# A two-way selective scan inside a twelve-stage decoder kernel: decays in SBUF, a part of the products by C on GpSimd

## The chip, the cores and the metric

The kernel runs on one core of a Trainium2 chip. The metric is the device time of one execution in microseconds (us), given as the median of several runs. The engines are TensorE (PE), VectorE (DVE), ScalarE (ACT), GpSimd (POOL) and SyncE (SP), which issues the DMAs.

## The reference, cut to what matters

The whole kernel is a decoder of four layers with three parts each on x of shape (4, 256, 128), each part followed by a residual and a layernorm. The change lies in the fourth of the twelve stages, a bidirectional Mamba block:

```python
x = _layernorm(x + _L1_attn_ref(x, ...))        # stage 4 of 12

def _mamba(x, in_w, conv_w, conv_b, xproj_w, dt_w, dt_b, A_log, D, out_w):   # x (4, 256, 128)
    xi, z = jnp.split(x @ in_w.T, 2, axis=-1)   # 256 channels each
    xc = silu(depthwise_conv(xi, conv_w, 4 taps, causal) + conv_b)
    dt, Bm, Cm = jnp.split(xc @ xproj_w.T, [8, 24], axis=-1)    # 8, 16 and 16 wide
    delta = softplus(dt @ dt_w.T + dt_b)
    A = -jnp.exp(A_log)                         # (256, 16)
    def step(h, inputs):                        # over 256 tokens, h (4, 256, 16)
        d_t, B_t, C_t, u_t = inputs
        h = h * exp(d_t[..., None] * A) + (d_t * u_t)[..., None] * B_t[:, None, :]
        return (h, einsum('bds,bs->bd', h, C_t))
    y = (scan of step) + xc * D
    return (y * silu(z)) @ out_w.T

xn = (x - mean(x)) * rsqrt(var(x) + 1e-5) * ln_g + ln_b
feat = concatenate([_mamba(xn, forward weights), flip(_mamba(flip(xn), backward weights))])
result = feat @ fus_w.T + fus_b + x
```

## The kernel before, in words

All 1024 tokens stay in SBUF. Every stage is a block of five instruction queues, one for each engine, written out by hand; semaphores (`sig[...]`) order them, and no planner is involved. `Entry` (L234) makes the layernorm of the stage before at the start of a stage: statistics, one root on ScalarE and a normalisation on VectorE. `TokenNorm` (L115) is that norm.

`two_way_mamba` (L2224) holds channels on partitions: two ways r (forward, backward), two halves h of 128 channels, 1024 tokens (four sequences of 256) along the free axis. Its parts:

- Opening. VectorE normalises x_tok, then takes statistics again of the result for the block's own norm and writes `xn`. GpSimd multiplies the taps into the input weights (`conv_w`, L2324) and makes diagonal matrices of D (`diag`, L2329). TensorE turns `xn`, makes the convolution as four accumulated products per half (`conv`, L2357), the gates (`gate`, L2370), B, C and dt (`project`), and the time steps' input (`time_steps`). ScalarE applies Silu, and abs, exp and log for softplus. VectorE finishes softplus with a series (`soft_steps`, L2500) for each way and half, and multiplies by xc (`du`).
- B and C go to HBM (`L1a_bc`) and come back row by row, broadcast to all partitions (`b_row`, `c_row`, two buffers each), issued on SP in one order.
- Scan. 64 steps k: way r, state n, half h = k % 2. GpSimd makes `dbu` = du * B row (L2338), ScalarE the decay exp(delta * A) into PSUM (`DA`, L2483), VectorE the scan from `DA` (PSUM) and `dbu` (SBUF) into `HS` (PSUM, L2545) and the product `hc` = HS * C row (L2551), and TensorE adds `hc` into y by a product with the identity (L2418). There is one `DA` and one `HS`, and two each of `dbu` and `hc`.
- Break after step 31: VectorE waits until TensorE has added the last `hc`, gates y (L2555), clears the decay's edge (L2538), and the second way starts. The end is the same and then the output product with `join` (L2425) and the sum into x_tok (L2561).

Of the kernel before, what the change touches and what calls it, by code (L numbers as in the profile page):

```python
# [20 lines left out]
P = 128  # L21
# [39 lines left out]
class Core:  # L61


    def __init__(self, ctx, nc):
# [11 lines left out]
        self.eps_cols = sb("eps_cols", [P, 2], FP32)  # L76
# [38 lines left out]
class TokenNorm:  # L115
# [48 lines left out]
def load_stage(core, x, context, ident, ident16, next_loads):  # L164
# [6 lines left out]
    with ExitStack() as ctx:  # L171
        c_tok = core.tensor(ctx, "c_tok", [P, NT, P], FP32)
        with nc.Block(no_gpsimd_drain=True) as block:
            @block.gpsimd
            def _(pool):
                for value, col in core.eps.items():
                    pool.memset(col, 4.0 * value)
                pool.wait_ge(*loaded(64))
                pool.tensor_scalar(core.minus16[:, :], core.ident16[:, :], -1.0, None, ALU.mult)
# [54 lines left out]
class Entry:  # L234
# [1988 lines left out]

def two_way_mamba(core, w):  # L2224

# [7 lines left out]
    STATES = WAYS * N  # L2233
    DTS = 2 * N
    names = ("norm_steps rooted tile_ready tile_turned norm_ready weights_scaled a_exp a_ready diag_ready conv_ready z_ready "
             "xc_ready sz_ready xp_ready xp_taken pre_ready abs_ready exp_ready log_ready soft_steps delta_ready du_ready "
             "restart da_ready dbu_ready scanned hc_ready y_added y_gated join_ready join_taken out_ready zeroed "
             "doubled").split()
    sig = {n: core.counter("mb_" + n) for n in names}
    loaded, bc_stored = core.counter("mb_loaded"), core.counter("mb_bc_stored")  # L2240
    b_loaded = [core.counter(f"mb_b_loaded{u}") for u in range(2)]
    c_loaded = [core.counter(f"mb_c_loaded{u}") for u in range(2)]
    with ExitStack() as ctx:
# [3 lines left out]
        cols = sb("cols", [P, 2 + 2 * WAYS * HALVES])  # L2247
        in_w = sb("in_w", [P, WAYS, 4 * P])
        taps = sb("taps", [P, WAYS, T, 2 * P])
# [6 lines left out]
        norm = TokenNorm(core, ctx, "mb", 1e-5, sig["norm_steps"], sig["rooted"])  # L2256
        xn = sb("xn", [P, NT, P])
        xn_feat = sb("xn_feat", [P, B, S + 2 * PAD])
        conv_w = sb("conv_w", [P, WAYS, T, 2 * P])
# [4 lines left out]
        dbu, hc = (sb(n, [P, HALVES, TOK]) for n in ("dbu", "hc"))  # L2264
# [6 lines left out]
        def col_of(r, h, n):  # L2271
            c = 2 + 2 * (HALVES * r + h) + n
            return cols[:, c:c + 1]
# [11 lines left out]

        def pre(r, h):
            return pair(2 * r + 1 - h)

        DA, HS = flat(pair(0)), flat(pair(1))
        loads = [(out_w[:, :, :], "out_w"), (fus[:, :, :], "fus"), (cols[:, :], "cols"), (in_w[:, :, :], "in_w"),  # L2290
                 (taps[:, :, :, :], "taps"), (a[:, :, :, :], "a_log"), (xp[:, :, :, :], "xp"),
                 (dt_w[DTS:DTS + R + 1, :, :], "dt_w"), (fus_b[:, :], "fus_b")]
        ALL = 16 * len(loads)

        entry = yield [(dst, w[name].partition_broadcast(P) if name in ("taps", "fus_b") else w[name], loaded)
               for dst, name in loads]
        with nc.Block(no_gpsimd_drain=True) as block:
            @block.sync
            def _(sp):
                entry.on_sync(sp)  # L2300
                for r in range(WAYS):
                    sp.wait_ge(*sig["xp_taken"](r + 1))
                    sp.dma_start(w["bc"][r], xdb[0:DTS, r, :]).then_inc(bc_stored.sem, 16)
                sp.wait_ge(*bc_stored(16 * WAYS))
                for n in range(STATES):
                    r, state, u = n // N, n % N, n % 2
                    if n >= 2:
# [7 lines left out]
            def _(pool):  # L2315
                entry.on_gpsimd(pool)
# [4 lines left out]
                pool.wait_ge(*sig["zeroed"](3))  # L2321
                pool.wait_ge(*loaded(ALL))
                for r in range(WAYS):
                    pool.tensor_tensor(conv_w[:, r, :, :], taps[:, r, :, :],  # L2324
                                       in_w[:, r, 0:2 * P].unsqueeze(1).to_broadcast([P, T, 2 * P]),
                                       ALU.mult).then_inc(sig["weights_scaled"].sem, 1)
# [4 lines left out]
                pool.wait_ge(*sig["du_ready"](WAYS * HALVES))  # L2331
                for n in range(STATES):
                    r, u = n // N, n % 2
                    pool.wait_ge(*b_loaded[u](16 * (n // 2) + 16))
                    for h in range(HALVES):
                        if n:
                            pool.wait_ge(*sig["scanned"](2 * n + h - 1))
                        pool.tensor_tensor(dbu[:, h, :], du[:, r, h, :], b_row[:, u, :], ALU.mult)\  # L2338
# [3 lines left out]
            def _(pe):  # L2342
                pe.wait_ge(*loaded(ALL))
                for r in range(WAYS):
                    for h in range(HALVES):
                        c = (HALVES * r + h) * P
                        last = pe.matmul(ps[:, 7, c:c + P], out_w[:, r, h * P:(h + 1) * P], fus[:, r, :],
                                         start=True, stop=True)
                last.then_inc(sig["join_ready"].sem, 1)
# [5 lines left out]
                pe.wait_ge(*sig["zeroed"](3))  # L2355

                def conv(r):  # L2357
                    pe.wait_ge(*sig["weights_scaled"](r + 1))
                    if r:
                        pe.wait_ge(*sig["sz_ready"](HALVES))  # L2360
                    for h in range(HALVES):
                        for n in range(2):
                            for j in range(T):
                                at = j if r == 0 else 2 * PAD - j
                                last = pe.matmul(ps[:, 4 * r + 2 * h + n, :], conv_w[:, r, j, h * P:(h + 1) * P],
                                                 xn_feat[:, 2 * n:2 * n + 2, at:at + S], start=j == 0, stop=j == T - 1)
                        last.then_inc(sig["conv_ready"].sem, 1)

                def gate(r):
                    if r:  # L2370
                        pe.wait_ge(*sig["delta_ready"](HALVES))
                    else:
                        pe.wait_ge(*sig["join_taken"](1))
                    for h in range(HALVES):
                        for n in range(2):
                            last = pe.matmul(ps[:, 4 * (1 - r) + 2 * h + n, :], in_w[:, r, (2 + h) * P:(3 + h) * P],
                                             xn_feat[:, 2 * n:2 * n + 2, PAD:PAD + S], start=True, stop=True)
                        last.then_inc(sig["z_ready"].sem, 1)

                def project(r):  # L2380
                    pe.wait_ge(*sig["xc_ready"](HALVES * (r + 1)))
                    for n in range(2):
                        for h in range(HALVES):
                            last = pe.matmul(ps[0:DTS + R, 4 * r + n, :], xp[:, r, h, :],
# [11 lines left out]
                conv(0)  # L2396
# [343 lines left out]
```

## Time and profile before

| what | us |
|---|---|
| median of 3 runs | 1490.52 (1484.38 to 1490.86) |
| the profiled execution, own time | 1485.98 |
| its span | 1484.1 |
| stage 4, from 251.04 to 606.03 | 354.99 |
| its two scan loops | 118.30 and 118.29 |

The profile describes one execution. Times count from the start of the span. "PE", "DVE", "ACT", "POOL" and "SP" are the engines, PEld is TensorE's weight load, and SPq is SyncE's DMA queue. A row of the time order gives the start and the time of an instruction (or of several merged ones, with x and their count), the engine, the line, the operation, output <- inputs, the shape, and in brackets the idle time before it and what ended it. The time shown for an instruction can include time in which it was already started and held.

### The profile page before, as it was taken

How to read it: one execution, taken by the hardware profiler on the slowest of the kernel's cores; microseconds unless marked ns; L12 is line 12 of the kernel's file. 1: busy time of each engine (PE TensorE's matmuls, PEld its weight loads, DVE VectorE, ACT ScalarE, POOL GpSimd, SP SyncE). 2: the span in 40 equal slices, each digit the busy share in tenths (PEclk: the TensorE clock that was granted, in tenths of full speed). 3: DMA queues.
4: the chain of work that ended last, by engine and by line, in shares of the span. 5: the costliest groups of instructions: out<-in, count | busy, mean ns of one | idle time of the engine just before them, and what ended most of it. 6: DMA issues, size and time to landing. Idle time of an engine off the chain costs nothing. (4 is left out here: it accounts for less than half of the span.)

```text
span 1484.1 us, 20703 instructions
## 1 busy us (share of the span) xinstructions
PE 1205.3 (81%) x7934; PEld 671.3 (45%) x7953; DVE 908.7 (61%) x1695; ACT 520.4 (35%) x827; POOL 191.6 (13%) x129
## 2 busy tenths in 40 slices
PE   5798997874555555889899982798999798998997
PEld 4344664321111111523367752345666444665664
DVE  3476567278998998355442258684456753564445
ACT  1254222362332332134343332463226643332322
POOL 0100000204665665100000001000000020000000
PEclk9599998887999999789999995799999999999999
DMA  1620112011433442340011000800110000000111
GB/s 56 128 44 18 36 39 73 5 60 71 141 141 123 141 145 87 90 88 2 1 51 42 31 8 11 160 2 28 38 40 21 32 23 2 1 2 6 38 38 31
DMA packets 61335, 77.72 MB, mean 52 GB/s; under 512 B 6371, under 2 KB 50029, under 8 KB 61110
## 3 DMA queue, kind: packets, MB, share of 16 engines
q1 hardware_dynamic: 61238, 76.40, 17.9%
q8 instruction: 64, 1.05, 0.3%
q14 instruction: 33, 0.27, 0.1%
HBM read 66.16 MB, written 10.22 MB: 51 GB/s over the span
## 5 line engine op out<-in xcount | busy, mean ns | idle before, releaser
L2418 PE MATMUL ps<-mb_hc,ident 128*128 128x512 f32 x256 | 127.0, 618 | 108.6 <-DVE mb_hc L2551 108.6
L2338 POOL TENSOR_TENSOR mb_dbu<-mb_du,mb_b_row 128x1024 f32<-128x1024 f32 x64 | 150.5, 2352 | 165.6 <-DVE ps L2545 88.2
L1180 DVE TENSOR_REDUCE sa_mx<-ps 128x4 f32<-128x1024 f32 x96 | 116.6, 1223 | 65.0 <-PE ps L994 64.4
L2545 DVE TENSOR_TENSOR_SCAN ps<-ps,mb_dbu 128x1024 f32<-128x1024 f32 x64 | 147.1, 2299 | 12.7 <-ACT ps L2483 2.6
L1433 DVE TENSOR_TENSOR ff_hid<-ff_gate,ps 128x512 f32<-128x512 f32 x104 | 71.4, 688 | 115.4 <-PE ps L1382 98.5
L1112 ACT ACTIVATE sa_probs<-ps 128x1024 f32<-128x1024 f32 x96 | 98.4, 1025 | 102.1 <-PE ps L1029 102.1
L2483 ACT ACTIVATE ps<-mb_delta,mb_a 128x1020 f32<-128x1020 f32 x64 | 71.4, 1115 | 168.4 <-DVE ps L2545 160.0
L2418 PEld LDWEIGHTS ps<-mb_hc,ident 128*128 128x128 f32 x256 | 43.4, 189 | 192.2 <-DVE mb_hc L2551 161.6
L1420 ACT ACTIVATE ff_gate<-ps 128x512 f32<-128x512 f32 x104 | 62.0, 598 | 193.3 <-PE ps L1378 193.3
L1394 PEld LDWEIGHTS ps<-ff_ring,ff_hid 128*128 128x128 f32 x832 | 100.6, 192 | 23.5 <-issue 23.5
L1378 PE MATMUL ps<-x_feat,ff_ring 128*128 128x512 f32 x208 | 108.5, 604 | 0.0
L1382 PE MATMUL ps<-x_feat,ff_ring 128*128 128x512 f32 x208 | 107.5, 599 | 0.0
L1394 PE MATMUL ps<-ff_ring,ff_hid 128*128 128x128 f32 x832 | 100.8, 275 | 0.0
L1320 DVE SCALAR_TENSOR_TENSOR x_tok<-ps,ff_wt,x_tok 128x128 f32<-128x128 f32 x280 | 75.5, 344 | 8.6 <-PE ps L1394 4.0
L2551 DVE TENSOR_TENSOR mb_hc<-ps,mb_c_row 128x1024 f32<-128x1024 f32 x64 | 78.4, 1225 | 2.2
L1320 DVE SCALAR_TENSOR_TENSOR x_tok<-ps,ne_wt,x_tok 128x128 f32<-128x128 f32 x64 | 17.3, 343 | 87.3 <-PE ps L1546 87.3
L1546 PEld LDWEIGHTS ps<-ne_ring,ne_relu 128*128 128x128 f32 x512 | 62.0, 192 | 14.8 <-issue 14.8
L1607 ACT ACTIVATE ne_relu<-ps,ne_b 128x512 f32<-128x512 f32 x64 | 44.0, 688 | 68.1 <-PE ps L1529 68.1
L1382 PEld LDWEIGHTS ps<-x_feat,ff_ring 128*128 128x128 f32 x208 | 40.1, 193 | 50.8 <-issue 50.3
L1047 PE MATMUL ps<-sa_probs,sa_blocks 128*32 128x256 f32 x768 | 62.6, 398 | 0.0
L1546 PE MATMUL ps<-ne_ring,ne_relu 128*128 128x128 f32 x512 | 62.2, 275 | 0.0
L1529 PE MATMUL ps<-ne_normed,ne_ring 128*128 128x512 f32 x128 | 61.7, 607 | 0.4 <-DVE ne_normed L1621 0.4
(343 smaller groups left out, 1893.8 us busy)
## 6 DMA issues: line engine op xcount, KB each, us to landing
mb_b_row<-L1a_bc SPq DMA_DIRECT2D x32, 512.0 KB, 4.4
mb_c_row<-L1a_bc SPq DMA_DIRECT2D x32, 512.0 KB, 3.6
ne_ring<-in_L1f_mats SPq DMA_DIRECT2D x8, 512.0 KB, 3.6
ff_ring<-in_L0f_units SPq DMA_DIRECT2D x18, 192.0 KB, 2.4
ff_ring<-in_L3f_units SPq DMA_DIRECT2D x18, 192.0 KB, 2.3
ff_ring<-in_L2f_units SPq DMA_DIRECT2D x16, 192.0 KB, 2.3
sa_rows<-L0x_copies SPq DMA_DIRECT2D x12, 192.0 KB, 4.3
sa_rows<-L1x_copies SPq DMA_DIRECT2D x12, 192.0 KB, 4.1
```

The costliest lines, as they stand in the source:

```text
L1112: act.activation(probs[:, u % 2, p, :, :, :].rearrange("p a t q -> p a (t q)"), ps[:, PS_SC:PS_SC + 2, :], ACT.Exp, scale=SCALE).then_inc( ...
L1180: dve.tensor_reduce(mx[:, u % 2, 2 * p:2 * p + 2, :].rearrange("p a t -> p (a t)"), ps[:, 2 * p:2 * p + 2, :].rearrange("p a (t k) -> p (a ...
L1320: return dve.scalar_tensor_tensor(own, product, self.wt[:, t, e:e + 1], own, ALU.mult, ALU.add)
L1378: pe.matmul(ps[:, GATE + h, :], ring[:, s, 0:P], cols, start=True, stop=True)\
L1382: pe.matmul(ps[:, UP + h, :], ring[:, s, P:2 * P], cols, start=True, stop=True)\
L1394: last = pe.matmul(ps[:, OUT + 2 * (e % 2) + h, t * P:(t + 1) * P], hid[:, n % 2, h, t * P:(t + 1) * P], ring[:, n % SLOTS, 2 * P:3 * P], ...
L1433: dve.tensor_tensor(hid[:, n % 2, h, :], gate[:, n % 2, h, :], ps[:, UP + h, :], ALU.mult)\
L1546: last = pe.matmul(ps[:, out_bank(i, h), t * P:(t + 1) * P], relu[:, n % 2, h, t * P:(t + 1) * P], ring[:, e % 2, 1, u, :], start=u == t = ...
L2338: pool.tensor_tensor(dbu[:, h, :], du[:, r, h, :], b_row[:, u, :], ALU.mult)\
L2418: last = pe.matmul(ps[:, 4 + 2 * h + n, :], core.ident[:, :], hc[:, h, n * HALF:(n + 1) * HALF], start=False, stop=k // 2 % N == N - 1)
L2545: dve.tensor_tensor_scan(way(HS, r), way(DA, r), way(dbu[:, h, :], r), 0.0, ALU.mult, ALU.add)\
L2551: dve.tensor_tensor(hc[:, h, :], HS, c_row[:, u, :], ALU.mult).then_inc(sig["hc_ready"].sem, 1)
```

## The change

It rewrites `two_way_mamba` and touches what stands around it:

- The second norm is computed from the first norm's variance in closed form (`SecondNorm`) and `xn` straight from x_tok, ahead of x_tok's own normalisation.
- The half (0, 0) of the convolution is made on VectorE from a plain projection: one multiplication and three multiply-adds by tap columns. The loads are split into three semaphores, and the order of gates, convolutions and logarithms changes.
- The two decays lie in SBUF, in the memory of `taps[1]` and `conv_w[1]`, used alternately (`DA[k % 2]`). `dbu` has four buffers instead of two.
- In steps with k % 4 == 1 ("far" steps) the scan writes `FAR` (SBUF, the memory of `xn`), and GpSimd makes the product by C.
- The output products of the first way are put between steps 40 to 47, and the rest is made half by half; the first four tiles' statistics of the next norm are taken early.

```diff
+class SecondNorm:
+    def on_scalar(self, act):
+        act.wait_ge(*self.first.steps(self.first.gathered()))
+        act.activation(self.root[:, :], self.first.mv[:, :, 1], ACT.Sqrt, scale=4.0 * (1.0 + self.first.eps),
+                       bias=self.core.eps_squared).then_inc(self.rooted.sem, 1)
...
...
-        DA, HS = flat(pair(0)), flat(pair(1))
+        DA, HS = [flat(taps[1]), flat(conv_w[1])], flat(pair(1))
+        FAR = flat(xn)
+        loads = [(cols[:, :], w["cols"], first_loaded), (in_w[:, 0, :], w["in_w"][:, 0, :], first_loaded),
+                 (taps[0][:, :, :], w["taps0"].partition_broadcast(P), taps_loaded)]
...
             @block.sync
...
+                    if n == 2:
+                        store(1)
                     if n >= 2:
                         sp.wait_ge(*sig["dbu_ready"](2 * n - 2))
                     sp.dma_start(b_row[:, u, :], w["bc"][r, state].partition_broadcast(P)).then_inc(b_loaded[u].sem, 16)
                     if n >= 2:
-                        sp.wait_ge(*sig["hc_ready"](2 * n - 2))
+                        sp.wait_ge(*sig["hc_ready"](near(2 * n - 2)))
+                        sp.wait_ge(*sig["far_ready"](far(2 * n - 2)))
                     sp.dma_start(c_row[:, u, :], w["bc"][r, N + state].partition_broadcast(P)).then_inc(c_loaded[u].sem, 16)
...
             @block.gpsimd
...
+                def far_product(m):
+                    n, h = m // 2, m % 2
+                    pool.wait_ge(*sig["scanned"](m + 1))
+                    pool.wait_ge(*c_loaded[n % 2](16 * (n // 2) + 16))
+                    if m >= 2:
+                        pool.wait_ge(*sig["y_added"](m - 1))
+                    pool.tensor_tensor(hc[:, h, :], FAR, c_row[:, n % 2, :], ALU.mult)\
+                        .then_inc(sig["far_ready"].sem, 1)
+
+                for k in range(STEPS + INPUTS):
+                    if k >= INPUTS and is_far(k - INPUTS):
+                        far_product(k - INPUTS)
+                    if k < STEPS:
+                        n, h = k // 2, k % 2
+                        pool.wait_ge(*sig["du_ready"](HALVES if k < 2 else WAYS * HALVES))
+                        pool.wait_ge(*b_loaded[n % 2](16 * (n // 2) + 16))
+                        if k >= INPUTS:
+                            pool.wait_ge(*sig["scanned"](k - INPUTS + 1))
+                        pool.tensor_tensor(dbu[:, k % INPUTS, :], du[:, n // N, h, :], b_row[:, n % 2, :], ALU.mult)\
                             .then_inc(sig["dbu_ready"].sem, 1)
...
             @block.tensor
...
+                plain(PLAIN, 0, 0).then_inc(sig["projected"].sem, 1)
+                pe.wait_ge(*sig["zeroed"](3))
+                conv(0, 1)
+                gate(0, 0)
+                pe.wait_ge(*loaded(ALL))
                 project(0)
+                gate(0, 1)
+                pe.wait_ge(*sig["conv_steps"](T))
                 time_steps(0)
-                conv(1)
+                pe.wait_ge(*sig["sz_ready"](1))
+                conv(1, 0)
+                pe.wait_ge(*sig["sz_ready"](2))
+                conv(1, 1)
                 project(1)
                 time_steps(1)
...
             @block.scalar
...
+                channels(0, 0)
+                channels(0, 1)
+                gate(0, 0)
+                take_projected(0)
+                act.wait_ge(*loaded(ALL))
+                act.activation(a[:, :, :, :], a[:, :, :, :], ACT.Exp).then_inc(sig["a_exp"].sem, 1)
+                logarithms(0)
+                gate(0, 1)
+                channels(1, 0)
+                channels(1, 1)
+                take_projected(1)
+                act.wait_ge(*sig["a_exp"](1))
+                act.mul(a[:, :, :, :], a[:, :, :, :], -1.0).then_inc(sig["a_ready"].sem, 1)
+                logarithms(1)
+                gate(1, 0)
+                gate(1, 1)
...
             @block.vector
...
+                dve.tensor_scalar(out, z, tap(T - 1), None, ALU.mult).then_inc(sig["conv_steps"].sem, 1)
+                for j in range(1, T):
+                    dve.wait_ge(*sig["conv_steps"](j))
+                    dve.scalar_tensor_tensor(out[:, :, j:], z[:, :, 0:S - j], tap(T - 1 - j), out[:, :, j:],
+                                             ALU.mult, ALU.add).then_inc(sig["conv_steps"].sem, 1)
...
                     if k:
-                        dve.wait_ge(*sig["hc_ready"](k))
-                    dve.tensor_tensor_scan(way(HS, r), way(DA, r), way(dbu[:, h, :], r), 0.0, ALU.mult, ALU.add)\
+                        dve.wait_ge(*sig["hc_ready"](near(k)))
+                    if is_far(k) and far(k):
+                        dve.wait_ge(*sig["far_ready"](far(k)))
+                    dve.tensor_tensor_scan(way(FAR if is_far(k) else HS, r), way(DA[k % 2], r),
+                                           way(dbu[:, k % INPUTS, :], r), 0.0, ALU.mult, ALU.add)\
                        .then_inc(sig["scanned"].sem, 1)
...
+                    if not is_far(k):
+                        dve.wait_ge(*sig["scanned"](k + 1))
+                        dve.wait_ge(*c_loaded[u](16 * (n // 2) + 16))
+                        if k >= 2:
+                            dve.wait_ge(*sig["y_added"](k - 1))
+                        dve.tensor_tensor(hc[:, h, :], HS, c_row[:, u, :], ALU.mult).then_inc(sig["hc_ready"].sem, 1)
+                    if k == 2 * N:
+                        dve.wait_ge(*sig["y_added"](2 * N))
                         for g in range(HALVES):
+                            gate(0, g)
```

## Rows read from the trace of the kernel before

**Rows 1.** The page's busy time of each engine, share of the span, instructions.
```profile
PE 1205.3 (81%) x7934; PEld 671.3 (45%) x7953; DVE 908.7 (61%) x1695; ACT 520.4 (35%) x827; POOL 191.6 (13%) x129
```
**Rows 2.** Busy time by stretch: opening, two loops, end; length first, granted clock behind POOL.
```profile
251.04:349.08 98.04, 65.02 (x133) 26.73 (x134) 56.90 (x97) 39.21 (x39) 12.50 (x11) 0.75 0.14 46
349.08:467.38 118.30, 64.13 (x128) 21.77 (x127) 112.74 (x64) 34.57 (x31) 76.16 (x33) 0.99 0.38 138
473.12:591.41 118.29, 63.94 (x130) 21.76 (x128) 112.73 (x64) 34.57 (x31) 70.62 (x30) 1.00 0.35 120
591.41:606.03 14.62, 11.02 (x68) 9.56 (x69) 3.73 (x5) 0.00 (x0) 0.04 (x1) 0.88 0.00 0
```
**Rows 3.** Grouped lines from 349 to 591.5: busy us, mean ns, idle before, releasers.
```profile
L2338 POOL TENSOR_TENSOR mb_dbu<-mb_du,mb_b_row 128x1024 f32<-128x1024 f32 x63 | 148.2, 2353 | 88.2 <-DVE ps L2545 88.2
L2545 DVE TENSOR_TENSOR_SCAN ps<-ps,mb_dbu 128x1024 f32<-128x1024 f32 x64 | 147.1, 2299 | 12.7 <-ACT ps L2483 2.6 <-issue 1.2 <-DVE mb_hc L2551 1.0
L2418 PE MATMUL ps<-mb_hc,ident 128*128 128x512 f32 x253 | 125.7, 619 | 108.6 <-DVE mb_hc L2551 108.6
L2551 DVE TENSOR_TENSOR mb_hc<-ps,mb_c_row 128x1024 f32<-128x1024 f32 x64 | 78.4, 1225 | 2.2
L2483 ACT ACTIVATE ps<-mb_delta,mb_a 128x1020 f32<-128x1020 f32 x63 | 70.3, 1115 | 168.3 <-DVE ps L2545 160.0 <-DVE ps L2538 8.3
```
**Rows 4.** Time order of one step of the loop, VectorE and GpSimd.
```profile
367.53 2.30 DVE L2545 TENSOR_TENSOR_SCAN ps<-ps,mb_dbu 128x1024 f32<-128x1024 f32 x1
369.86 1.23 DVE L2551 TENSOR_TENSOR mb_hc<-ps,mb_c_row 128x1024 f32<-128x1024 f32 x1
369.91 2.36 POOL L2338 TENSOR_TENSOR mb_dbu<-mb_du,mb_b_row 128x1024 f32<-128x1024 f32 x1 [1.27 <-DVE ps L2545]
```
**Rows 5.** Time order and single lines (min/median/max ns, first and last start), VectorE beside GpSimd.
```profile
1185.62 1.73 POOL L436 CAST xa_k<-xa_kT 128x512 bf16<-128x512 f32 x3 [1.80 <-ACT xa_kT L604]
1185.55 0.17 DVE L154 TENSOR_TENSOR norm_root<-norm_root,norm_var 128x8 f32<-128x8 f32 x1
1185.75 0.49 DVE L156 SCALAR_TENSOR_TENSOR norm_rstd<-norm_root,norm_rstd 128x8 f32<-128x8 f32 x1
267.36 1.21 DVE L2499 SCALAR_TENSOR_TENSOR x_tok<-x_tok,mb_fus_b 128x1024 f32<-128x1024 f32 x1
L2329 POOL TENSOR_SCALAR mb_diag<-ident,mb_cols x4: 597/602/1483, 265.8 to 267.6; 128x128 f32<-128x128 f32 x4
261.07 4.75 POOL L2324 TENSOR_TENSOR mb_conv_w<-mb_taps,mb_in_w 128x1024 f32<-128x1024 f32 x2 [6.89 <-DMA mb_fus_b<-in_L1a_fus_b]
L160 DVE TENSOR_SCALAR mb_xn<-x_tok,mb_mv,mb_rstd x8: 338/380/2378, 260.5 to 266.4; 128x128 f32<-128x128 f32 x8
```
**Rows 6.** Time order in the opening, the instructions that the steps rest on.
```profile
254.88 2.14 DVE L160 TENSOR_SCALAR x_tok<-x_tok,norm_mv,norm_rstd 128x128 f32<-128x128 f32 x8
260.45 6.39 DVE L160 TENSOR_SCALAR mb_xn<-x_tok,mb_mv,mb_rstd 128x128 f32<-128x128 f32 x8
268.24 16.02 PE L2365 MATMUL ps<-mb_xn_feat,mb_conv_w 128*128 128x512 f32 x32 [0.87 <-ACT mb_xn_feat L2441]
284.10 3.61 PE L2376 MATMUL ps<-mb_xn_feat,mb_in_w 128*128 128x512 f32 x8
299.52 0.69 DVE L2509 TENSOR_SCALAR mb_large<-mb_hc 128x1024 int32<-128x1024 f32 x1 [30.95 <-ACT mb_hc L2468]
325.88 0.69 DVE L2509 TENSOR_SCALAR mb_large<-mb_dbu 128x1024 int32<-128x1024 f32 x1 [5.81 <-ACT mb_dbu L2468]
346.42 0.06 DVE L2538 MEMSET ps<- 128x4 f32 x1
```
**Rows 7.** Time order at the end of the stage.
```profile
593.48 2.36 DVE L2555 TENSOR_TENSOR mb_sz<-ps,mb_sz 128x1024 f32<-128x1024 f32 x2 [2.08 <-PE ps L2418]
595.89 9.04 PE L2425 MATMUL ps<-mb_join,mb_sz 128*128 128x128 f32 x64 [2.45 <-DVE mb_sz L2555]
```
**Rows 8.** The page's DMA issues: KB each, us from issue to landing.
```profile
mb_b_row<-L1a_bc SPq DMA_DIRECT2D x32, 512.0 KB, 4.4
```

More of the change, by code:

```diff
@@ L2342, in _ @@
             def _(pe):
[L2343 to L2349, printed above, removed]
                 for t in range(NT):
@@ L2369, in gate @@
[L2369 to L2378, printed above, removed]
+                pe.wait_ge(*first_loaded(32))
@@ new lines, in plain, with conv @@
+                def plain(p, r, first_col):
+                    for n in range(2):
+                        last = pe.matmul(pair(p)[:, n, :], in_w[:, r, first_col:first_col + P],
+                                         xn_feat[:, 2 * n:2 * n + 2, PAD:PAD + S], start=True, stop=True)
+                    return last
+                def conv(r, h):
+                    pe.wait_ge(*sig["weights_scaled"](r + 1))
+                    weights = conv_w[r] if r == 0 else conv_w[r][:, :, h * P:(h + 1) * P]
+                    for n in range(2):
+                        for j in range(T):
+                            at = j if r == 0 else 2 * PAD - j
+                            last = pe.matmul(pair(CONV[r, h])[:, n, :], weights[:, j, :],
+                                             xn_feat[:, 2 * n:2 * n + 2, at:at + S], start=j == 0, stop=j == T - 1)
+                    last.then_inc(sig["conv_ready"].sem, 1)
@@ L2380, in project, with gate @@
+                def gate(r, h):
+                    plain(GATE[r, h], r, (2 + h) * P).then_inc(sig["z_ready"].sem, 1)
                 def project(r):
@@ L2415, in _ @@
                         h = k % 2
-                        pe.wait_ge(*sig["hc_ready"](k + 1))
+                        if is_far(k):
+                            pe.wait_ge(*sig["far_ready"](far(k + 1)))
+                        else:
+                            pe.wait_ge(*sig["hc_ready"](near(k + 1)))
                         for n in range(2):
@@ new lines, in channels, with gate @@
+                def channels(r, h):
+                    if (r, h) == (0, 0):
+                        act.wait_ge(*sig["conv_steps"](T))
+                        src = two(xc[:, 0, 0, :])
+                    else:
+                        act.wait_ge(*sig["conv_ready"](CONV_ORDER[r, h]))
+                        src = pair(CONV[r, h])
+                    act.activation(two(xc[:, r, h, :]), src, ACT.Silu, bias=col_of(r, h, CONV_B))\
+                       .then_inc(sig["xc_ready"].sem, 1)
+                def gate(r, h):
+                    act.wait_ge(*sig["z_ready"](HALVES * r + h + 1))
+                    act.activation(two(sz[:, r, h, :]), pair(GATE[r, h]), ACT.Silu).then_inc(sig["sz_ready"].sem, 1)
@@ L2641, in layout @@
             cols += [m[n][h * P:(h + 1) * P] for n in ("conv_b", "D")]
+    cols += list(ways[0]["conv_w"][:P, 0, :].T)
     d["L1a_cols"] = np.stack(cols, axis=1)
@@ L2650, in layout @@
     d["L1a_in_w"] = both(lambda m: m["in_w"].T)
-    d["L1a_taps"] = np.stack([m["conv_w"][:, 0, :].T for m in ways])
+    d["L1a_taps0"], d["L1a_taps1"] = ways[0]["conv_w"][P:, 0, :].T, ways[1]["conv_w"][:, 0, :].T
     d["L1a_a_log"] = both(lambda m: halved(m["A_log"]))
```

303 lines of the change are left out of this document (173 added, 130 removed).

## The prediction

> **What bounds the kernel now.** I read the page first: DVE 61%, PE 81% of the span, twelve stages with different limits [rows 1]. Only the fourth stage changes, so next came the busy time by stretch [rows 2]. The stage runs from 251.04 to 606.03: an opening of 98.04 us up to the first scan, two scan loops of 118.30 and 118.29 with a 5.74 us break between them (467.38 to 473.12), and an end of 14.62. In the loops DVE is busy 112.7 of 118.3. The grouped lines say with what: 64 scans of 2.299 and 64 products by C of 1.225 [rows 3]; in time order they alternate without a gap, 3.697 a step (118.30 / 32), 3.69 without the rare stalls [rows 4]. All scans together waited 2.6 us for ACT's decays [rows 3]. So DVE's own queue sets the loop; ACT, PE and GpSimd (POOL, 2.352 a product) follow it.
>
> What the reader has to see beyond that is where operands lie. The scan reads one operand from PSUM (the decays) and one from SBUF (`dbu`), the product one from PSUM (`HS`) and one from SBUF (`c_row`). Beside them a POOL product keeps its 2.36 us, and scan and product keep theirs [rows 4]. The change puts the decays into SBUF: each scan then has two SBUF inputs, while POOL works on SBUF all the time.
>
> **What rows say of two SBUF inputs beside POOL.** Four places [rows 5]. (1) POOL casts from 1185.62 (0.6 us each). The DVE instruction at 1185.55, with both inputs in SBUF, starts before it and takes 0.17; the next, at 1185.75, also 128x8 and two SBUF tensors, takes 0.49 and ends at 1186.24, as the first cast does. (2) From 267.36 to 268.57 DVE runs x_tok*2+fus_b, two SBUF inputs; POOL's `diag` products took 597 to 602 ns, but the one that started at 267.6 took 1483, so it ended some 0.5 after DVE's end. (3) While POOL makes `conv_w`, 261.07 to 265.81, two normalisations of one SBUF input (normally 0.34) take 2378 ns: each sat out a POOL product, and one slipped in between. (4) A one-PSUM-input operation shows none of this [rows 4]. I read: such an instruction and a POOL instruction that reads SBUF exclude each other over their whole length, both ways, and take turns.
>
> **The loop.** POOL's work rises from 64 to 80 products, since steps k%4==1 hand it the product by C: 80 x 2.352 = 188.2. DVE keeps 64 x 2.299 = 147.1 of scans and 48 x 1.225 of products.
> - If scans exclude POOL: 147.1 + 188.2 = 335.3 must pass in turn; DVE's products, one PSUM input, lie beside POOL's. The step is then 2.30 + 1.25 x 2.35 = 5.24 against 3.69. Running ahead by four buffers doesn't help: both engines run out of turns, not of data, and moving products to POOL makes it worse. Spans overstate what is held: the normalisation at 261.2 was let in at about 261.2 + 2.378 - 0.34 = 263.24, 2.17 after POOL's start. With 2.17 for each POOL product the sum is 147.1 + 173.6 = 320.7; with 0.2 of handing over a step on top of full spans 348. I take 328, 64 x 5.1: rows (1) and (3) show held instructions ending with the holder. Against 236.6: +91, bounds +79 to +111. (The bound if nothing is excluded is the rival below.)
> - The decays a step ahead, and POOL's inputs four ahead, are worth nothing by themselves: 2.6 us of waits in 64 steps [rows 3].
> - The far product's new wait: in PE's queue it holds the additions behind it, and DVE's product two steps on waits for these. With PE at 2.0 a step (125.7 / 64) and POOL going over to the far product at the scan's end that is 4.4 after this end, against 6.0 until DVE wants it: nothing while POOL is free, and contained in the turns where it isn't.
>
> The Trainium skill, page "SBUF — State Buffer", section "SBUF: two separate sides", says that VectorE and GpSimd share one pair of SBUF ports, and that an instruction of VectorE with two SBUF inputs and one of GpSimd that reads SBUF hold it exclusively for their whole length. The rows above agree for scalar_tensor_tensor; for a scan no row of this trace can. By the page the loop is 335 plus handing over; without it, 215.
>
> **The opening.** The first exponential that frees DVE comes at 299.52, after 30.95 us in which DVE waits [rows 6].
> - The second norm no longer needs the first's result: `xn` starts at 254.9, where x_tok's normalisation starts now, instead of 260.45, and takes 2.1 instead of 6.39, plus about 1.2 for a POOL half product (128x512) beside it: last tile at 258.2 instead of 266.8.
> - +1.4 for transpose and copy, as now (268.24 - 266.84): 259.6. Plain projection, 4 of the 8 records that take 3.6: 1.8. Half the first convolution: 8.0 of 16.02. One gate 1.8. `project` then starts at 271.2, not 287.7 (284.10 + 3.61): -16.4. Beside it DVE's four tap operations, 4 x 1.23 = 4.9 from 261.4, end at 266.4 and their Silu at 267.6, ahead of PE's half at 269.4: hidden by 2 to 3 us; without that cover they would cost their excess alone.
> - ACT takes exp right behind abs, its table already there from `a`: some 3.0 less. First exp near 280.1: -19.4.
> - DVE then has 4 x 10.27 of series (299.52 to 346.42 less the 5.81 wait [rows 6]). The second way comes from PE and ACT: conv(1,1) waits for gate(0,1), which waits behind ACT's logarithms, about 287.8; then half a convolution 8.0, a pass of ACT 1.1 [rows 3], `project` 3.6 (8 records, as the gates), a pass 1.1, half of `time_steps` 2.0, and abs, table load and exp some 3.4: 307 against DVE free at 300.7: a wait of 6.4 replaces 5.81, +0.6. The two early POOL products fall into it.
> - The first decay is made under the last series: the 2.6 us before the first scan go.
> Sum -21.4; bounds -16 (POOL and series block each other twice) to -25 (part of the 5.8 goes). The `loaded` DMAs are split; three first ones land earlier, the other eight are issued on SP 0.4 each and are wanted at 271: nothing.
>
> **Break and end.** The break keeps two gates of 1.18 and loses the wait for PE and the fresh decay: 5.74 - 2.5 = -3.2. At the end [rows 7] half the output products (64 records, 9.04 us) are made inside the loop where PE has room, and a quarter before the last gate: what follows the last product is 2.08 (PE), 1.18 (gate), 1.1 (first 4 tiles), 0.69, 0.8 for four early statistics, 0.69, about 7.1 instead of 14.62, and the next stage has four statistics fewer, 0.8: -8.3. If the slower loop (PE busy 2 of 5.1 us instead of 2 of 3.7) lets the clock fall from the 1.00 it has there [rows 2] to half, +2.
>
> **Sum.** Profiled execution 1485.98 (span 1484.1 and 1.9 around it). 1486 + 91 - 21.4 - 3.2 - 8.3 = 1544. The three runs have 1484.4 to 1490.9, median 4.5 above the profiled one; I add 2: 1546. Own range: +79 - 37 to +111 - 25, so 1528 to 1574 with the spread of runs.
>
> **Rivals.**
> - B, scans exclude nothing (faster). Then DVE has 48 x 3.69 + 16 x 2.36 = 214.9, POOL 188 hidden under it: -21.7, with -32.9 elsewhere 1431, 1433 for the median. For it: no scan with two SBUF inputs stands beside POOL in this trace, and the loop's pieces run freely now. Against: rows (1) and (2) are for the same kind of operands. Its upper bound is 1450: B rows for k+4 are issued on SP behind the wait for the C row's release, and a late one (4.4 us to land [rows 8]) delays a far product by up to 1 us, 16 times.
> - C, shared in part. A scan takes 2.30 where a product over the same elements takes 1.225, so its ports may be free every other cycle and POOL may run at half pace beside it. Per four steps 9.2 + (11.75 - 4.6) = 16.35, 4.09 a step, 262 in all: +25 - 33, 1480. It decides if POOL keeps over half its pace; below a quarter or so it is slower than now.
> - D, exclusion holds, but it only holds POOL back, never DVE. This gives the forecast's time: POOL still finds only the time outside scans, and DVE then waits for `dbu`.
>
> **How the numbers follow.** Exclusion 0.79, B 0.14, C 0.07. 0.5% (about 7 us) is what a measurement can tell from no change. Exclusion is slower by 2.5% at its lower end: slower 0.79. B and most of C are faster: 0.18; 0.03 within 0.5%. Leaving out B and the outer tails leaves about 0.8 for 1476 to 1578; exclusion's own range is 1528 to 1574. Predicted 1546.
>
> **What would show it.** Right: scans at a mean well over 2.3 (up to 4.6, waiting counted) or long DVE waits for `dbu`, POOL products over 3 us, loops of 155 to 175 each, the first scan 21 us earlier (near 327 to 328), the end near 7. Wrong: scans of 2.30 and POOL products of 2.35 side by side; loops near 108 would be B, near 130 C. An opening that starts scans after 335 would mean that the second way's chain or POOL beside the series is dearer than I priced.

## The result, and the profile after

The changed kernel takes 1563.09 us (median of four runs, 1552.51 to 1565.12; a fifth took 1559.67) against 1489.78: a ratio of 1.0484, 95% interval 1.0438 to 1.0529. It is slower by 73 us, where 56 were forecast.

**The stage by stretch.** Busy time of the changed kernel in the opening, in both loops with the break, and in the end. Columns as in [rows 2]: length, then PE, PEld, DVE, ACT, POOL, then granted clock, DMA share, GB/s.

```profile
248.37:326.96 78.59, 57.06 (x118) 23.30 (x119) 55.07 (x85) 39.49 (x40) 12.58 (x11) 0.79 0.19 61
326.96:663.28 336.32, 174.60 (x299) 70.21 (x298) 277.47 (x117) 71.10 (x62) 298.23 (x78) 0.73 0.27 92
663.28:671.21 7.93, 6.19 (x39) 4.56 (x37) 4.60 (x9) 0.00 (x0) 0.00 (x0) 1.00 0.00 0
```

The opening fell from 98.04 to 78.59 (-19.5), the end from 14.62 to 7.93 (-6.7), and both loops with the break grew from 242.33 (349.08 to 591.41) to 336.32 (+94.0). Together +67.9, in a span that grew by 66.3. A busy DVE (277 of 336) and a busy POOL (298 of 336) don't mean that they work side by side: a held instruction is counted as busy.

**The three kinds of scan and POOL's products**, single lines with min/median/max ns. Before, every scan took 2.30 and every POOL product 2.35 [rows 3].

```profile
L2698 DVE TENSOR_TENSOR_SCAN ps<-mb_taps,mb_dbu x32: 2265/4375/4490, 327.0 to 653.7; 128x1024 f32<-128x1024 f32 x32
L2698 DVE TENSOR_TENSOR_SCAN mb_xn<-mb_conv_w,mb_dbu x16: 2829/2832/3161, 330.6 to 650.9; 128x1024 f32<-128x1024 f32 x16
L2698 DVE TENSOR_TENSOR_SCAN ps<-mb_conv_w,mb_dbu x16: 2793/2905/2971, 339.2 to 657.3; 128x1024 f32<-128x1024 f32 x16
L2709 DVE TENSOR_TENSOR mb_hc<-ps,mb_c_row x48: 1223/1224/1226, 329.3 to 662.1; 128x1024 f32<-128x1024 f32 x48
L2443 POOL TENSOR_TENSOR mb_dbu<-mb_du,mb_b_row x64: 2336/4330/4398, 299.0 to 647.3; 128x1024 f32<-128x1024 f32 x64
L2431 POOL TENSOR_TENSOR mb_hc<-mb_xn,mb_c_row x16: 4246/4332/4339, 339.9 to 653.8; 128x1024 f32<-128x1024 f32 x16
```

Scans with two SBUF inputs are stretched to 2.83, 2.91 and 4.38; the products, whose one input lies in PSUM, keep 1.224 in every case. A POOL product beside a scan now shows 4.33, its own turn and a scan's, each about 2.15 to 2.17 long.

**One group of four steps in time order**, VectorE and GpSimd (with it [rows 4] may be compared).

```profile
398.55 2.83 DVE L2698 TENSOR_TENSOR_SCAN mb_xn<-mb_conv_w,mb_dbu 128x1024 f32<-128x1024 f32 x1 [0.20 <-DVE mb_hc L2709]
399.19 4.34 POOL L2443 TENSOR_TENSOR mb_dbu<-mb_du,mb_b_row 128x1024 f32<-128x1024 f32 x1
401.30 4.38 DVE L2698 TENSOR_TENSOR_SCAN ps<-mb_taps,mb_dbu 128x1024 f32<-128x1024 f32 x1
403.49 4.33 POOL L2431 TENSOR_TENSOR mb_hc<-mb_xn,mb_c_row 128x1024 f32<-128x1024 f32 x1
405.71 1.23 DVE L2709 TENSOR_TENSOR mb_hc<-ps,mb_c_row 128x1024 f32<-128x1024 f32 x1
407.07 2.91 DVE L2698 TENSOR_TENSOR_SCAN ps<-mb_conv_w,mb_dbu 128x1024 f32<-128x1024 f32 x1
407.79 4.33 POOL L2443 TENSOR_TENSOR mb_dbu<-mb_du,mb_b_row 128x1024 f32<-128x1024 f32 x1
...
411.79 1.22 DVE L2709 TENSOR_TENSOR mb_hc<-ps,mb_c_row 128x1024 f32<-128x1024 f32 x1 [1.81 <-PE ps L2537]
413.11 10.93 POOL L2443 TENSOR_TENSOR mb_dbu<-mb_du,mb_b_row 128x1024 f32<-128x1024 f32 x3 [0.99 <-DMA mb_b_row<-L1a_bc]
...
419.07 2.83 DVE L2698 TENSOR_TENSOR_SCAN mb_xn<-mb_conv_w,mb_dbu 128x1024 f32<-128x1024 f32 x1 [0.20 <-DVE mb_hc L2709]
```

Read it as turns: the scan at 398.55 ends at 401.38, the POOL product at 399.19 waits for it and ends at 403.53, the scan at 401.30 waits for that and ends at 405.68, and so on. The period is 419.07 - 398.55 = 20.52, 5.13 a step. Two gaps stand in it: DVE waits 1.81 for PE, POOL 0.99 for a B row. Not every group is like this one: five of DVE's sixteen waits for PE in this execution are about 6.1 long (see e9).

DVE's wait for PE has a second part that the prediction left out. PE idles before it can add the far product; then comes a stretch at half the granted clock (0.50, the 1.2 GHz level):

```profile
407.87 8.30 PE L2537 MATMUL ps<-mb_hc,ident 128*128 128x512 f32 x12 [7.49 <-POOL mb_hc L2431]
...
407.80:411.80 4.00, 3.93 (x5) 1.85 (x6) 2.19 (x2) 1.15 (x1) 4.00 (x2) 0.50 0.66 225
```

PE needs until 411.8 for the first four of these products, some 3.9 us where a step's four take 1.98 at full clock, and DVE, ready at 409.98, goes on at 411.79. Over both loops the granted clock fell from 0.99 and 1.00 to 0.73.

### The profile page after: what moved, and what is told of

It reads as the page before. It is cut to its first block and busy times, and to the rows that moved or that the text cites. A ratio compares the mean times of both kernels' runs of the same rounds, so it can differ in the third digit from the quotient of the medians.

```text
span 1550.4 us, 20767 instructions
## 1 busy us (share of the span) xinstructions
PE 1235.0 (80%) x7922; PEld 687.0 (44%) x7941; DVE 957.3 (62%) x1668; ACT 521.2 (34%) x827; POOL 341.9 (22%) x146
## 5 line engine op out<-in xcount | busy, mean ns | idle before, releaser
L2537 PE MATMUL ps<-mb_hc,ident 128*128 128x512 f32 x256 | 162.3, 788 | 155.6 <-POOL mb_hc L2431 122.5
L2443 POOL TENSOR_TENSOR mb_dbu<-mb_du,mb_b_row 128x1024 f32<-128x1024 f32 x64 | 234.8, 3690 | 88.0 <-DVE mb_du L2666 59.7
L2537 PEld LDWEIGHTS ps<-mb_hc,ident 128*128 128x128 f32 x256 | 60.9, 252 | 249.5 <-POOL mb_hc L2431 136.9
L2698 DVE TENSOR_TENSOR_SCAN ps<-mb_taps,mb_dbu 128x1024 f32<-128x1024 f32 x32 | 125.5, 3921 | 2.0
L2709 DVE TENSOR_TENSOR mb_hc<-ps,mb_c_row 128x1024 f32<-128x1024 f32 x48 | 58.8, 1224 | 51.7 <-PE ps L2537 50.6
L2621 ACT ACTIVATE mb_taps<-mb_delta,mb_a 128x1020 f32<-128x1020 f32 x32 | 36.7, 1147 | 160.0 <-DVE ps L2698 156.6
L2621 ACT ACTIVATE mb_conv_w<-mb_delta,mb_a 128x1020 f32<-128x1020 f32 x32 | 36.7, 1146 | 102.1 <-DVE mb_xn L2698 52.6
L2431 POOL TENSOR_TENSOR mb_hc<-mb_xn,mb_c_row 128x1024 f32<-128x1024 f32 x16 | 69.2, 4323 | 4.5 <-DVE mb_xn L2698 4.5
L1619 ACT ACTIVATE ne_relu<-ps,ne_b 128x512 f32<-128x512 f32 x64 | 44.0, 687 | 67.9 <-PE ps L1541 67.8
```

Source lines behind the costliest of these rows:

```text
L2443: pool.tensor_tensor(dbu[:, k % INPUTS, :], du[:, n // N, h, :], b_row[:, n % 2, :], ALU.mult)\
L2537: last = pe.matmul(ps[:, 4 + 2 * h + n, :], core.ident[:, :], hc[:, h, n * HALF:(n + 1) * HALF], start=False, stop=k // 2 % N == N - 1)
L2621: act.activation(by_batch(DA[k % 2])[:, :, lo:lo + S - 1], by_batch(delta[:, r, h, :])[:, :, lo:lo + S - 1], ACT.Exp, scale=a[:, r, h, sta ...
L2698: dve.tensor_tensor_scan(way(FAR if is_far(k) else HS, r), way(DA[k % 2], r), way(dbu[:, k % INPUTS, :], r), 0.0, ALU.mult, ALU.add)\
```

## The experiments

The theory: a scan with both inputs in SBUF and a POOL instruction that reads SBUF exclude each other, so a group of steps costs the sum of the times for which they hold each other off. The main rivals: such a scan is slow by itself; or the far products and the waits that came with them cost the time. "Loops" below is from the start of the first scan to the end of the last product by C, the break included.

| kernel | loops, us | time, us | ratio to before (95%) |
|---|---|---|---|
| before | 242.3 | 1486.7 to 1489.8 (medians) | |
| changed | 336.3 | 1563.09 | 1.0484 (1.0438 to 1.0529) |
| e1, changed, no far products | 275.5 | 1494.19 | 1.0045 (1.0027 to 1.0064) |
| e2, before, decay in SBUF | 302.0 | 1545.23 | 1.0376 (1.0343 to 1.0409) |
| e3, changed, decays in PSUM | 243.1 | 1465.72 | 0.9845 (0.9808 to 0.9882) |
| e4, changed, POOL only writes | 254.3 | 1474.89 (one run) | |
| e5, changed, three B rows | 311.5 | 1528.71 | 1.0290 (1.0271 to 1.0310) |
| e6, e3 and three B rows | 222.7 | 1444.81 | 0.9715 (0.9697 to 0.9733) |
| e7, e6 and every third product | 216.8 | 1439.73 | 0.9681 (0.9666 to 0.9695) |
| e8, e3, no far products | 239.6 | 1461.86 | 0.9832 (0.9814 to 0.9850) |

**e1: no far products.**

```diff
     def is_far(k):
-        return k % EVERY == 1
+        return False
...
     def far(steps):
-        return (steps + EVERY - 2) // EVERY
+        return 0
```

> The changed kernel with every product by C back on VectorE; decays stay in SBUF. Exclusion (a scan with two SBUF inputs and a GpSimd product take turns): GpSimd has 64 instead of 80 products, a step needs one scan and one product, 2.15 + 2.17 = 4.3 to 4.4 us instead of 5.13, so both loops together fall from 336 to about 280 and the time to about 1507. Rival (the scans are slow by themselves when both inputs lie in SBUF, or the new waits cost it): 16 products of 1.3 us come back onto VectorE and the time rises by about 21 to 1584.

Measured: 1494.19, loops 275.5. Giving 16 products of 1.22 back to the engine that was thought to be the bound made the kernel 69 us faster, where 56 were expected and the rival said 21 slower. The loops fell by 60.8, and from one profiled execution to the other the gain is 57 (1552.51 to 1495.77); the rest is that the changed kernel's other executions lie above its profiled one. VectorE's rows, then GpSimd's:

```profile
404.02 1.22 DVE L2708 TENSOR_TENSOR mb_hc<-ps,mb_c_row 128x1024 f32<-128x1024 f32 x1
405.37 2.91 DVE L2697 TENSOR_TENSOR_SCAN ps<-mb_conv_w,mb_dbu 128x1024 f32<-128x1024 f32 x1
408.32 1.22 DVE L2708 TENSOR_TENSOR mb_hc<-ps,mb_c_row 128x1024 f32<-128x1024 f32 x1
...
397.49 12.94 POOL L2442 TENSOR_TENSOR mb_dbu<-mb_du,mb_b_row 128x1024 f32<-128x1024 f32 x3
```

A step is 4.30 (408.32 - 404.02), one scan's turn and one product's: 12.94 / 3 = 4.31 for POOL.

**e2: only the place of the decay, in the kernel before.** The second edit holds the clearing of the decay's edge until GpSimd has read the taps, whose memory the decay now takes; it acts ahead of the loops.

```diff
-        DA, HS = flat(pair(0)), flat(pair(1))
+        DA, HS = flat(taps[:, 0, :, :]), flat(pair(1))
...
+                        dve.wait_ge(*sig["weights_scaled"](WAYS))
```

> The kernel before with one edit: the decay is written to SBUF (memory of the taps) instead of PSUM. Exclusion: the step goes from 3.70 to about 4.35, +0.65 x 64 = +42, 1532; scans are shown at well over 2.3 us. Rival (operands' place doesn't matter): 1490, scans at 2.30. If scans read SBUF more slowly even alone, the first scan, beside which GpSimd also works, doesn't tell, but scans after GpSimd's last product do: 2.30 under exclusion.

Measured: 1545.23. Moving the decay costs 58 us, more than the 42 expected. The time order of VectorE and GpSimd says why:

```profile
397.81 1.22 DVE L2552 TENSOR_TENSOR mb_hc<-ps,mb_c_row 128x1024 f32<-128x1024 f32 x1
...
402.40 1.22 DVE L2552 TENSOR_TENSOR mb_hc<-ps,mb_c_row 128x1024 f32<-128x1024 f32 x1
402.51 2.35 POOL L2338 TENSOR_TENSOR mb_dbu<-mb_du,mb_b_row 128x1024 f32<-128x1024 f32 x1 [2.30 <-DVE ps L2546]
403.76 3.26 DVE L2546 TENSOR_TENSOR_SCAN ps<-mb_taps,mb_dbu 128x1024 f32<-128x1024 f32 x1
407.06 1.22 DVE L2552 TENSOR_TENSOR mb_hc<-ps,mb_c_row 128x1024 f32<-128x1024 f32 x1
...
644.41 2.36 POOL L2338 TENSOR_TENSOR mb_dbu<-mb_du,mb_b_row 128x1024 f32<-128x1024 f32 x1 [2.24 <-DVE ps L2546]
...
650.32 2.30 DVE L2546 TENSOR_TENSOR_SCAN ps<-mb_taps,mb_dbu 128x1024 f32<-128x1024 f32 x1
```

With two `dbu` buffers POOL may start only once a scan has ended, and starts 0.14 later (402.51). Its product keeps its 2.35, though a scan is waiting from 403.76 on, and this scan ends at 407.02, 2.16 after the product's end at 404.86. So the two take turns; they don't run beside each other at a lower pace, which was rival C. The steps are 4.59 and 4.66 (397.81, 402.40, 407.06), 4.63 in the mean, against 4.30 in e1, where POOL's next product is already issued and waits behind the scan. Running ahead is worth 0.33 a step under exclusion; the forecast had it at nothing.

The last scan, at 650.32, stands behind POOL's last product and takes 2.30 with the same two SBUF inputs. In e1 the last two scans (601.18 and 604.87) do too. Such a scan is not slow by itself.

**e3: the decays in PSUM, still a step ahead.** Two pairs of banks take turns as decay and state. After a far step the decay of the next step goes to the other pair, whose state has already been read. ScalarE clears the edge columns; all output products stand at the end.

```diff
-        DA, HS = [flat(taps[1]), flat(conv_w[1])], flat(pair(1))
+        X = [0]
+        for k in range(1, STEPS):
+            X.append(1 - X[k - 1] if is_far(k - 1) else X[k - 1])
+        DA, HS = [flat(pair(x)) for x in X], [flat(pair(1 - x)) for x in X]
...
+                    if k and is_far(k - 1):
+                        act.wait_ge(*sig["hc_ready"](near(k - 1)))
...
+                    elif k:
+                        act.wait_ge(*sig["scanned"](k))
```

> The changed kernel with decays in PSUM: two pairs of banks take turns as decay and state, changing after each far step, so the decay is still a step ahead where VectorE has no product, and no scan has two SBUF inputs. All output products come at the end. Exclusion: scans 2.30, GpSimd products 2.35, 13.4 us per four steps, loops 215 to 225 instead of 336, end 3 to 4 us longer: 1445 to 1455. Rival (far products, four inputs ahead and their waits are what costs): no great change from 1563. Late B rows may add up to 1 us per four steps.

Measured: 1465.72, 97 below the changed kernel with all its far products still on POOL, and 11 above the expectation. The scans are back, and so are POOL's products (single lines):

```profile
L2712 DVE TENSOR_TENSOR_SCAN ps<-ps,mb_dbu x48: 2290/2298/2299, 329.4 to 569.0; 128x1024 f32<-128x1024 f32 x48
L2712 DVE TENSOR_TENSOR_SCAN mb_xn<-ps,mb_dbu x16: 2278/2290/2291, 333.1 to 562.8; 128x1024 f32<-128x1024 f32 x16
```

A scan that writes SBUF (the second row) is not held either: it is the second SBUF input that matters. But the loops are 243.1, not 215 to 225. Three of the waits (who waited, on whom, us in total, times, longest):

```profile
PE ps L2552 <- POOL mb_hc L2440: 64.5, 15, 6.6
...
POOL mb_dbu L2452 <- DMA mb_b_row<-L1a_bc: 52.4, 20, 4.6
...
DVE mb_hc L2720 <- PE ps L2552: 24.5, 14, 4.0
```

This is a chain: a late B row holds POOL, POOL's far product stands behind it in the queue, PE waits for that, and VectorE's next product waits for PE. That the B row starts it is tested in e6.

**e4: GpSimd writes and reads nothing.** From step 4 on `dbu` is filled with a constant.

```diff
-                        pool.tensor_tensor(dbu[:, k % INPUTS, :], du[:, n // N, h, :], b_row[:, n % 2, :], ALU.mult)\
...
+                            made = pool.memset(dbu[:, k % INPUTS, :], 0.25)
```

> The changed kernel; from step 4 on GpSimd fills dbu with a constant (it writes SBUF and reads nothing) instead of the product du * B row. Left out: that product. If only GpSimd instructions that read SBUF exclude a scan, the scans beside the fills take 2.3 and only those beside a far product are held, 240 us for the loops, 1465. If any GpSimd instruction excludes a scan, scans are held by the rest of a fill (each about 1 us) and their mean is near 2.8 to 3, loops 250 or more.

Measured, one run: 1474.89. VectorE's and GpSimd's rows:

```profile
400.87 4.02 POOL L2431 TENSOR_TENSOR mb_hc<-mb_xn,mb_c_row 128x1024 f32<-128x1024 f32 x1
...
404.14 2.91 DVE L2702 TENSOR_TENSOR_SCAN ps<-mb_conv_w,mb_dbu 128x1024 f32<-128x1024 f32 x1
...
409.83 2.30 DVE L2702 TENSOR_TENSOR_SCAN ps<-mb_taps,mb_dbu 128x1024 f32<-128x1024 f32 x1
410.26 1.84 POOL L2447 MEMSET mb_dbu<- 128x1024 f32 x2 [4.48 <-issue]
```

The two fills from 410.26 to 412.10 lie wholly inside a scan with two SBUF inputs; the scan takes 2.30 and the two fills 1.84 together. The remaining far product (400.87) still holds the scan at 404.14 and is held itself. So these scans are not slow by themselves, and a POOL instruction that only writes doesn't exclude them. The loops of 254.3 are longer than the 240 expected and by themselves would fit the other case (250 or more). The scans decide: two of the three kinds have a median of 2.29, and the kind that stands beside the far product has 2.90. The late B rows, 43.0 us of POOL's waits, are the likely rest; no run separates them here.

The Trainium skill, page "SBUF — State Buffer", section "SBUF: two separate sides", limits the rule for two SBUF inputs to GpSimd instructions that read SBUF. The trace agrees: 2.30 beside fills, 2.91 beside a product.

**e5: three B row buffers in the changed kernel**, each row issued a state earlier, ahead of the C row's wait on SP.

```diff
+                load_b(0)
                 for n in range(STATES):
+                    if n + 1 < STATES:
+                        load_b(n + 1)
```

> The changed kernel with three B row buffers instead of two, each B row issued one state earlier on SP, ahead of the wait for the C row. In the changed kernel GpSimd waited 28.3 us for B rows while every turn of the ports counts. If that wait is lost time, the loops fall by up to 28 us, period 19.5 instead of 20.5 per four steps (16 us): 1545 to 1550. If it overlaps VectorE's scans (the turns are limited by something else), the time stays at 1563 (profile 1550).

Measured: 1528.71, loops 311.5, 25 shorter. The time fell by more than the 13 to 18 expected: 24 from one profiled execution to the other (1552.51 to 1528.51), 34 by the medians. VectorE's wait for PE fell as well, from 50.6 to 32.6. POOL no longer waits for B rows:

```profile
396.86 4.34 POOL L2438 TENSOR_TENSOR mb_hc<-mb_xn,mb_c_row 128x1024 f32<-128x1024 f32 x1
401.15 15.23 POOL L2450 TENSOR_TENSOR mb_dbu<-mb_du,mb_b_row 128x1024 f32<-128x1024 f32 x4
416.35 4.34 POOL L2438 TENSOR_TENSOR mb_hc<-mb_xn,mb_c_row 128x1024 f32<-128x1024 f32 x1
```

The period is 416.35 - 396.86 = 19.49. Four scans of 2.15 and five products of 2.17 make 19.45: this kernel runs at the exclusion's own limit, with nothing between the turns, though VectorE still waits for PE. The period of 20.52 in the changed kernel is this one and POOL's wait of 0.99.

**e6: e3 with three B rows.**

> Decays in PSUM in turns (as e3) and three B row buffers. In e3 the period was 14.5 to 15 us per four steps instead of 13.4, with GpSimd waiting 3 us for a B row just ahead of the far product and VectorE then 1 to 1.8 us for TensorE. If the B row is the cause, the period falls to 13.5, loops 239 to about 217: 1445. If TensorE's falling clock after its 4 us of idling is the cause, it stays near 1465.

Measured: 1444.81, loops 222.7. The B rows were the cause in e3; VectorE's period is 414.72 - 401.16 = 13.56, against the 13.4 of the sum without exclusion. TensorE's clock didn't start it, then, but was a link behind it: in e3 PE idled 4.34 before a far product at 400.12 and then took 8.09 for twelve products, where three steps' twelve take 5.94 at full clock; over the loops the granted clock was 0.84 in e3 and is 0.92 here. The loops are 5.7 over the expected 217, most of it in two longer groups at the break:

```profile
401.16 2.29 DVE L2719 TENSOR_TENSOR_SCAN mb_xn<-ps,mb_dbu 128x1024 f32<-128x1024 f32 x1 [0.20 <-DVE mb_hc L2727]
403.58 2.30 DVE L2719 TENSOR_TENSOR_SCAN ps<-ps,mb_dbu 128x1024 f32<-128x1024 f32 x1
...
414.72 2.29 DVE L2719 TENSOR_TENSOR_SCAN mb_xn<-ps,mb_dbu 128x1024 f32<-128x1024 f32 x1 [0.20 <-DVE mb_hc L2727]
```

**e7: e6 with every third product on GpSimd** (EVERY = 3).

> As e6, with every third product on GpSimd (k % 3 == 1). VectorE needs 2 x 3.69 + 2.4 = 9.8 us per three steps, GpSimd 4 x 2.33 = 9.3: both nearly full. If the waits hide, 3.27 a step instead of 3.37, 6 us less than e6; if GpSimd, TensorE and VectorE wait for each other now, equal or slower than e6.

Measured: 1439.73, loops 216.8. This is the fastest version, 3.2% below the kernel before and 7.9% below the changed one (1439.73 / 1563.09 = 0.921). It is 5 us under e6, where 6 were expected; the four runs of each don't overlap (1437.78 to 1441.25 against 1441.44 to 1447.81), but they nearly touch.

**e8: e3 with every product on VectorE.**

> As e3, but every product by C on VectorE: the opening and the rest of the change with the scan loop as it was before, 3.70 a step. Expected: opening -19 us, break and end some -5 against the kernel before, 1462 to 1466, loops 237. If far products were worth something already in e3, e8 is slower than e3 by up to 5; if e3's late B rows ate their whole gain, equal.

Measured: 1461.86, at the lower edge of the expectation; e3 at 1465.72 is not faster. With two B row buffers the far products gain nothing even without exclusion, with three they gain: e6 is 17 below e8, and e7 22. A third B row alone would bring e8 little: its scans wait for `dbu` once, for 0.6 us. And e8 against before, 25 us, is about what opening, break and end bring by themselves.

**e9, e10: the changed kernel again.** Its profiled execution had 1552.5 and its other runs 1559.7 to 1565.1.

> The changed kernel unchanged, once more. Its profiled execution took 1552.5, its other runs 1559.7 to 1565.1. If a run near 1560 is caught, the trace shows where the 10 us lie: in the loops (a period longer than 20.52 us per four steps, by GpSimd waiting longer for B rows) or in other stages (spread over them).

> The same again, for a second execution: loops of 336 and a rest as in the first profile, or 10 us more in one of them.

Measured: 1567.35 and 1555.06 (the kernel before, run with them, took 1493.71); the first has loops of 344.3, the second of 336.1. VectorE's and GpSimd's rows of the first:

```profile
403.25 2.83 DVE L2698 TENSOR_TENSOR_SCAN mb_xn<-mb_conv_w,mb_dbu 128x1024 f32<-128x1024 f32 x1 [0.20 <-DVE mb_hc L2709]
...
399.49 13.02 POOL L2443 TENSOR_TENSOR mb_dbu<-mb_du,mb_b_row 128x1024 f32<-128x1024 f32 x3 [2.97 <-DMA mb_b_row<-L1a_bc]
412.48 4.33 POOL L2431 TENSOR_TENSOR mb_hc<-mb_xn,mb_c_row 128x1024 f32<-128x1024 f32 x1
...
420.77 1.23 DVE L2709 TENSOR_TENSOR mb_hc<-ps,mb_c_row 128x1024 f32<-128x1024 f32 x1 [6.11 <-PE ps L2537]
422.13 4.38 DVE L2698 TENSOR_TENSOR_SCAN ps<-mb_taps,mb_dbu 128x1024 f32<-128x1024 f32 x1
```

This is a long group: POOL waits 2.97 for a B row, the product of the scan at 403.25 ends at 416.81 (412.48 + 4.33), PE adds it and what stands behind it in the queue, and VectorE stands for 6.11. Its period is 422.13 - 399.49 = 22.64 (a scan starts at 399.49 too). Long groups stand in the first profile as well:

```profile
467.20 4.34 POOL L2431 TENSOR_TENSOR mb_hc<-mb_xn,mb_c_row 128x1024 f32<-128x1024 f32 x1
471.50 2.34 POOL L2443 TENSOR_TENSOR mb_dbu<-mb_du,mb_b_row 128x1024 f32<-128x1024 f32 x1
471.98 0.43 SPq L2397 DMA_DIRECT2D mb_b_row<-L1a_bc  x1
475.46 1.22 DVE L2709 TENSOR_TENSOR mb_hc<-ps,mb_c_row 128x1024 f32<-128x1024 f32 x1 [6.06 <-PE ps L2537]
476.78 10.93 POOL L2443 TENSOR_TENSOR mb_dbu<-mb_du,mb_b_row 128x1024 f32<-128x1024 f32 x3 [2.94 <-DMA mb_b_row<-L1a_bc]
```

So short and long groups are mixed in every execution; they differ in number. VectorE's waits for PE of about 6 us are five in the first profile, five in e10 and nine in e9, where VectorE waited 66.7 us for PE in all instead of 50.6. Four more long groups at 2.1 each (22.64 - 20.52) come to about the 8.3 us by which the loops of e9 and e10 differ; the other 4 of the 12.3 between their times lie outside the loops.

The rows show the path too. The C row is issued on SP when the far product has ended, and the B row behind it: 471.54 to 471.98 here, 407.82 to 408.25 in the short group. POOL goes on 5.2 to 5.3 after the far product's end in both (476.78, 413.11). In the short group one scan's turn fills part of that time (POOL's product shows 4.33), in the long one VectorE stands and POOL's product takes its bare 2.34. What puts a group into the one kind or the other wasn't found.

## Why the prediction was right, and where its terms were off

- **The loop.** Exclusion was named from three places outside the loop [rows 5], none with a scan; the fourth was the loop itself, where scans and products with one input in PSUM run freely [rows 4]. e2 shows it for the scan by the decay's place alone, e1 and e3 from the other side. Rivals B (1433) and C (1480) fell. Rival D, that only POOL is held, gives the same sum, as the prediction says, but not these rows: scans show up to 4.49, so VectorE is held too.
- **Its size** was taken at 328 for 64 steps; without the break it is 334.1 (336.32 - 2.18), +97.5 instead of +91. That it came this near is in part luck, as two errors offset each other. The turns alone cost 19.45 per four steps, 311 in all, 17 below the 328: the waiting scan's turn is 2.15, not 2.30, and the 7 us for handing over are none in e5. The rest, 23 us, goes with the late B rows (e5), which the forecast had at nothing. (The lower bound of +79 doesn't follow from its own 320.7 either, which gives +84.)
- **The step that failed** is the far product's wait together with the B row behind it. The prediction had this wait at "nothing while POOL is free, and contained in the turns where it isn't". It took PE at 2.0 a step; after the idle time at half the clock it was 3.9, and VectorE waits 50.6 us for PE. Yet that alone costs nothing: in e5 VectorE still waits 32.6 us for PE at a granted clock of 0.74, and the period is at the turns' limit. But the far product also releases the C row, and the B row is issued behind that on SP, so POOL itself waits, 28.3 us in all. That was priced in rival B only, at up to 16 us, and belonged into the forecast, where POOL is the engine that must not wait. e5 takes this wait away, and 25 us with it; in e9 it is 35.6, and the loops are 33 above e5's.
- **"POOL's inputs four ahead, are worth nothing by themselves"** holds where nothing is excluded: e8's step is still 3.69. Under exclusion running ahead is worth 0.33 a step (e2 against e1), some 21 us. The forecast's sum was not hurt by it, since its terms took POOL as always issued.
- **The opening** was forecast at -21.4 and is -19.5. The first exponential frees DVE at 278.33, 29.96 after the stage's start, forecast 29.1 (280.1 - 251.04). The second way's wait is 7.61 instead of 6.4: conv(1,1) wasn't held by ScalarE's logarithms; PE ran both halves in one stretch of 16.8 and was the later one. 0.9 and 1.2 make the 2 us.
- **Break and end.** The break is 2.18 (503.01 to 505.19), -3.6 where -3.2 was forecast. The end was put at -8.3 with 0.8 of it in the next stage; in the stage it is -6.7 against -7.5: 7.93 us where 7.1 was composed. The clock did fall in the loops, but in the end it was 1.00; the +2 for it wasn't needed there.
- **From the profile to the median.** The profiled execution is 1552.5, 8.5 above the forecast of 1544; the median lies 10.6 higher still, and the +2 for this was too small. e9 shows an execution 12 above another of the same program (e10), 8 of it by more long groups; the runs between 1559.7 and 1565.1 weren't traced, so for them this is only likely.

## What to carry to other kernels

Before an operand of a VectorE instruction is moved from PSUM to SBUF, count how many of its tensors then lie in SBUF and what GpSimd reads at that time: with two, the two engines' times added up here, and work shifted to GpSimd made it worse. Look for evidence in stages where the two meet by chance: here a held instruction of eight columns showed the same as the long ones. Where an engine has become the one that must never wait, give its loads one more buffer and take them out from behind others' waits: here three B rows in place of two, issued earlier, took 25 us off the loops of the slow version and 20 off those of the fast one.

## What the runs showed of the hardware that was not expected

- Where two instructions exclude each other, one that is already issued and waits costs less than one that starts on a semaphore: a step of one scan and one product takes 4.30 in e1 and 4.63 in e2.
- Fills by GpSimd (two in 1.84) run inside a scan with two SBUF inputs without stretching it (2.30, e4); products of 2.35 exclude it.
- The scan's place of writing doesn't matter: with one SBUF input it takes 2.29 into SBUF and 2.30 into PSUM beside GpSimd's products (e3).
- The same program mixes groups of 20.52 and 22.64 in its loop, in changing number (five long waits in e10, nine in e9); why a group becomes long stays open.
- After 7.49 us without work the granted clock of TensorE was 0.50, and the first four products took 3.9 us instead of 1.98. In e5, where the turns set the period, such waits cost no time.
